# A gated-attention kernel: the depool product in three fp32r parts, and the rank masks moved ahead of the query product and the low parts

## The diff under test

The depool product is made in three fp32r parts. For that ScalarE rounds the scaled context and the decay weights, and GpSimd subtracts the rounded ones. The context tile has one buffer of 1024 columns in place of two, and its load waits for the low part of the tile before. The depooled rows lie in the buffer that also holds e1m, so their copy out of PSUM also waits for the users of e1m, and the residual is added into the x tile. The rank product goes from behind the gates to ahead of the query product, into bank 0, and VectorE makes both masks ahead of the low parts of the low-rank rows. The transposes of the low-rank rows no longer wait for the reading of the logits. The two halves of the state update swap their banks. In the prologue the weights are staged in other buffers, the value weights are loaded after the output weights have been split, and the state is cleared last.

```diff
-        ctx = sb("ctx", [P, 2, DG])
+        ctx = sb("ctx", [P, DG])
+        ctx_hi, ctx_lo = (sb(n, [P, D], F32R) for n in ("ctx_hi", "ctx_lo"))
...
-        depool = sb("depool", [P, D])
+        dep_hi, dep_lo = (sb(n, [P, P], F32R) for n in ("dep_hi", "dep_lo"))
...
-        resid = e1m
+        depool = e1m
...
+        def twice(eng, semaphore, tile, part):
+
+            if not isinstance(tile, int) or tile >= 0:
+                eng.wait_ge(semaphore, 2 * tile + part)
...
-                at(sp, s["resid_made"], t - 2)
+                at(sp, s["x1_made"], t - 2)
                 sp.dma_start(xs[:, par, :], x_rows[bass.ds(t * P, P), :]).then_inc(x_in[par], 16)
 
             def load_ctx(t, par):
-                at(sp, s["dep_made"], t - 2)
-                at(sp, s["ctx_sq"], t - 2)
+                twice(sp, s["lo_split"], t - 1, 1)
                 row = sp.value_load(first_row[0:1, bass.ds(t, 1)], min_val=0, max_val=B * PLEN - P)
-                sp.dma_start(ctx[:, par, :], ctx_rows[bass.ds(row, P), :]).then_inc(ctx_loaded[par], 16)
+                sp.dma_start(ctx[:, :], ctx_rows[bass.ds(row, P), :]).then_inc(ctx_loaded[par], 16)
 
...
-            pool.wait_ge(s["wo_split"], KC)
-            g.memset(state[:, :, :, :], 0.0)
-            g.memset(depool_last[:, :], 0.0).then_inc(s["zeroed"], 1)
             for n, (stage, hi, lo) in enumerate(zip(w_stage, (wq_hi, wk_hi, wv_hi), (wq_lo, wk_lo, wv_lo))):
                 for k in range(KC):
                     pool.wait_ge(s["weights_rounded"], n * KC + k + 2)
                     g.tensor_tensor(lo[:, k, :], stage[k][:, :], hi[:, k, :].bitcast(F32), ALU.subtract).then_inc(s["weights_split"], 1)
+            pool.wait_ge(s["weights_split"], 3 * KC)
+            g.memset(state[:, :, :, :], 0.0)
+            g.memset(depool_last[:, :], 0.0).then_inc(s["zeroed"], 1)
...
-                    g.tensor_tensor(xs[:, pa, :], xs[:, pa, :], b_in_s[:, :], ALU.add).then_inc(s["xb_made"], 1)
+                    g.tensor_tensor(xs[:, pa, :], xs[:, pa, :], b_in_s[:, :], ALU.add).then_inc(s["ctx_scaled"], 1)
                 if live(a):
                     at(pool, s["ctx_sq"], a)
-                    g.tensor_tensor(ctx[:, pa, 0:D], ctx[:, pa, 0:D], g_init_s[:, :], ALU.mult).then_inc(s["ctx_scaled"], 1)
+                    g.tensor_tensor(ctx[:, 0:D], ctx[:, 0:D], g_init_s[:, :], ALU.mult).then_inc(s["ctx_scaled"], 1)
+                    twice(pool, s["hi_rounded"], a, 1)
+                    at(pool, s["dep_made"], a - 1)
+                    g.tensor_tensor(ctx_lo[:, :], ctx[:, 0:D], ctx_hi[:, :].bitcast(F32), ALU.subtract).then_inc(s["lo_split"], 1)
...
+                    twice(pool, s["hi_rounded"], a, 2)
+                    g.tensor_tensor(dep_lo[:, :], w_depool[:, :], dep_hi[:, :].bitcast(F32), ALU.subtract).then_inc(s["lo_split"], 1)
...
-                    at(pool, s["kt1_made"], a - 1)
-                    dense_rows(pool, a - 1)
-                    at(pool, s["x1_made"], a - 1)
-                    at(pool, s["xb_made"], a)
-                    g.tensor_tensor(resid[:, :], depool[:, :], xs[:, pa, :], ALU.add).then_inc(s["resid_made"], 1)
+                    twice(pool, s["ctx_scaled"], a, 1)
+                    g.tensor_tensor(xs[:, pa, :], depool[:, :], xs[:, pa, :], ALU.add).then_inc(s["resid_made"], 1)
...
+                    twice(act, s["ctx_scaled"], a, 2)
+                    at(act, s["dep_made"], a - 1)
+                    sc.copy(ctx_hi[:, :], ctx[:, 0:D]).then_inc(s["hi_rounded"], 1)
...
+                    at(act, s["dep_w_made"], a)
+                    at(act, s["dep_made"], a - 1)
+                    sc.copy(dep_hi[:, :], w_depool[:, :]).then_inc(s["hi_rounded"], 1)
...
+                    act.wait_ge(s["dep_moved"], 16 * b + 16)
...
                     at(pe, s["low_out"], b)
-                    at(pe, s["l_read"], b)
                     at(pe, s["res_made"], b - 2)
                     for h in range(3):
                         last = te.transpose(bank[2][:, h * P:(h + 1) * P], low_tok[:, h * P:(h + 1) * P], ident[:, :])
                     last.then_inc(s["low_turned"], 1)
+                    at(pe, s["rank_made"], b)
+                    mm(bank[0][:, 0:P], ones_b[:, :], rank_diag[:, :], start=True, stop=True).then_inc(s["same_made"], 1)
                     at(pe, s["x1_made"], b)
                     for k in range(KC):
                         last = times(bank[7][:, :], xn_hi, xn_lo, wq_hi, wq_lo, k)
                     last.then_inc(s["q1_made"], 1)
 
                     at(pe, s["low_copied"], b)
+                    at(pe, s["l_read"], b)
+                    at(pe, s["same_used"], b)
                     gates().then_inc(s["z_made"], 1)
-                    at(pe, s["rank_made"], b)
-                    at(pe, s["a1_masked"], b - 1)
-                    mm(bank[6][:, P:2 * P], ones_b[:, :], rank_diag[:, :], start=True, stop=True).then_inc(s["same_made"], 1)
                     at(pe, s["dist_made"], b + 1)
                     for k in range(KC):
                         last = keys(k)
                     last.then_inc(s["k1_made"], 1)
-                    at(pe, s["same_used"], b)
+                    at(pe, s["a1_masked"], b - 1)
                     up().then_inc(s["k2_made"], 1)
                 if live(c):
...
-                    at(pe, s["dep_w_made"], a)
-                    at(pe, s["ctx_scaled"], a)
+                    twice(pe, s["hi_rounded"], a, 1)
+                    twice(pe, s["hi_rounded"], a, 2)
+                    twice(pe, s["lo_split"], a, 1)
+                    twice(pe, s["lo_split"], a, 2)
                     at(pe, s["dep_copied"], a - 1)
-                    mm(bank[4][:, :], w_depool[:, :], ctx[:, pa, 0:D], start=True, stop=True).then_inc(s["dep_made"], 1)
-                if live(c):
-
-                    for bk, prs, made in ((6, (0, 1), s["kv0_made"]), (5, (2, 3), s["kv1_made"])):
+                    mm(bank[4][:, :], dep_hi[:, :], ctx_hi[:, :], start=True, stop=False)
+                    mm(bank[4][:, :], dep_hi[:, :], ctx_lo[:, :], start=False, stop=False)
+                    mm(bank[4][:, :], dep_lo[:, :], ctx_hi[:, :], start=False, stop=True).then_inc(s["dep_made"], 1)
+                if live(c):
+
+                    for bk, prs, made in ((5, (0, 1), s["kv0_made"]), (6, (2, 3), s["kv1_made"])):
...
-                    at(pe, s["kv1_added"], b - 1)
+                    at(pe, s["kv0_added"], b - 1)
                     turn(5, e2p).then_inc(s["q2_turned"], 1)
...
+                    at(dve, s["same_made"], b)
+                    at(dve, s["a2_masked"], b - 2)
+                    at(dve, s["gt2_made"], b - 1)
+                    ve.scalar_tensor_tensor(mask2[:, pb, :], bank[0][:, 0:P], l_best[:, 0:1], triu[:, :], ALU.is_equal, ALU.mult)
+                    ve.scalar_tensor_tensor(cum_mat2[:, :], bank[0][:, 0:P], l_best[:, 0:1], cum_mat1[:, :].bitcast(F32),
+                                            ALU.is_equal, ALU.mult).then_inc(s["same_used"], 1)
                     at(dve, s["low_turned"], b)
                     at(dve, s["k2_made"], b - 1)
                     at(dve, s["z_made"], b - 1)
...
                     ve.tensor_scalar(gate_l[:, :, :], pair_z[:, :, :], -1.0, 87.0, ALU.mult, ALU.min).then_inc(s["z_neg"], 1)
                     at(dve, s["x1_moved"], b)
                     ve.tensor_scalar(sig[:, :], bank[2][:, :], -1.0, 87.0, ALU.mult, ALU.min).then_inc(s["g_neg"], 1)
-                    at(dve, s["same_made"], b)
-                    at(dve, s["a2_masked"], b - 2)
-                    at(dve, s["gt2_made"], b - 1)
-                    ve.scalar_tensor_tensor(mask2[:, pb, :], bank[6][:, P:2 * P], l_best[:, 0:1], triu[:, :], ALU.is_equal, ALU.mult)
-                    ve.scalar_tensor_tensor(cum_mat2[:, :], bank[6][:, P:2 * P], l_best[:, 0:1], cum_mat1[:, :].bitcast(F32),
-                                            ALU.is_equal, ALU.mult).then_inc(s["same_used"], 1)
...
+                    at(dve, s["kt1_made"], b)
+                    dense_rows(dve, b)
...
-                    ve.scalar_tensor_tensor(x1[:, :], bank[7][:, :], rs_a[:, 0:1], resid[:, :], ALU.mult,
+                    ve.scalar_tensor_tensor(x1[:, :], bank[7][:, :], rs_a[:, 0:1], xs[:, pa, :], ALU.mult,
```

More of the change, by code:

```diff
@@ L210, in xattn_ffn @@
         hi_no = scratch[1][:, 3, 0:NCOL]
-        w_stage = [[depool, q2, q1, k1], [x1, e1p, e1m, e2p], [o, e2m, q1_t[:, :, :].rearrange("p a t -> p (a t)"), k2_exp]]
+        w_in_t = [o, e2m, q1_t[:, :, :].rearrange("p a t -> p (a t)"), k2_exp]
         wo_rows = [xs[:, 1, :], depool_last[:, :], *(state[:, :, :, :].rearrange("p a s d -> p (a s d)")[:, j * D:(j + 1) * D] for j in range(2))]
+        w_stage = [[ctx[:, 0:D], q2, q1, k1], [x1, e1p, e1m, e2p], wo_rows]
         w_low = kt1[:, :, :].rearrange("p a n -> p (a n)").rearrange("p (c n) -> p c n", c=KC)
```

(66 more changed lines are left out.)

12 lines of the change are left out of this document (7 added, 5 removed).

## What the kernel has to compute

```python
# block 1, xattn, on h = layernorm(x)
h = einsum('bld,ed->ble', rmsnorm(h, g_res), W_in) + b_in
hp = rmsnorm(ctx, g_init)[..., :512]
s = scan over p of  s_p = a * s_(p-1) + b * hp_p          # a = exp(-dt), dt = -log(-expm1(-0.001))
x = x + s[b, plug(b, t)] + h                              # plug: boundaries seen so far, less one
# block 2, ffn, on y = layernorm(x)
q1, k1, v = y @ Wq * scale, y @ Wk, y @ Wv
q2, k2 = y @ Wqa @ Wqb * scale, softmax_per_head(y @ Wka @ Wkb)
gk1, gk2 = log_sigmoid(y @ Wg1a @ Wg1b + bg1) / 16, log_sigmoid(y @ Wg2a @ Wg2b + bg2) / 16
e = softmax(y @ We); mask = one_hot(top1(e)); fac = e * mask
o = gla(q1, k1, v, gk1) + sum over experts of gla(q2*fac_e, k2*fac_e, v, gk2*mask_e)
g = y @ Wga @ Wgb
x = x + (o * rsqrt(mean_per_head(o*o) + 1e-5) * norm_w * g * sigmoid(g)) @ Wo
```

## Baseline

| | |
|---|---|
| median of 3 runs | 2269.05 us (2265.47 to 2271.85) |
| the profiled execution's own time | 2271.72 us |
| its span | 2270.0 us |
| TensorE (PE) busy | 2197.9 us, 97% |
| TensorE weight loads (PEld) busy | 1662.0 us, 73% |
| VectorE (DVE) busy | 1988.9 us, 88% |
| ScalarE (ACT) busy | 1364.6 us, 60% |
| GpSimd (POOL) busy | 1089.4 us, 48% |
| mean granted clock of TensorE | 0.986 of full speed |
| chain that ended last | PE 95%, DVE 3% |
| SyncE's queue: context tile | 64 transfers of 512 KB, 3.6 us to landing |
| SyncE's queue: depool's last row to all partitions | 64 transfers of 256 KB, 11.2 us to landing |

### Profiler output for the unedited kernel

One profiled execution on the slowest core, in us unless ns is written; L12 is line 12 of the kernel. 1 busy time (PEld: TensorE's weight loads), 2 busy tenths in 40 slices (PEclk: granted clock), 3 DMA queues, 4 the chain that ended last, 5 costly groups with the idle time before them and its releaser, 6 DMA issues.

```text
span 2270.0 us, 49193 instructions
## 1 busy us (share of the span) xinstructions
PE 2197.9 (97%) x15855; PEld 1662.0 (73%) x15855; DVE 1988.9 (88%) x4440; ACT 1364.6 (60%) x2719; POOL 1089.4 (48%) x888
## 2 busy tenths in 40 slices
PE   5499999999999999999999999999999999999997
PEld 3377777777777777777777777777777777777775
DVE  5788988988988988898898898898898889889885
ACT  1466666665665665665666666666565566566653
POOL 4544544545444544544554454544554454455442
PEclk9699999999999999999999999999999999999998
DMA  4233233233233223323323323323322332332330
GB/s 127 42 43 36 37 46 44 27 45 46 26 44 46 27 43 46 28 42 46 33 37 46 40 31 45 46 25 44 46 26 43 46 27 42 46 29 41 46 19 10
DMA packets 51186, 91.52 MB, mean 40 GB/s; under 512 B 15252, under 2 KB 15348, under 8 KB 51160
## 3 DMA queue, kind: packets, MB, share of 16 engines
q1 hardware_dynamic: 46112, 89.60, 31.5%
q10 hardware_dynamic: 5048, 1.59, 0.3%
HBM read 57.22 MB, written 16.78 MB: 33 GB/s over the span
## 4 chain that ended last, share of the span: by engine, by line
PE 95%; DVE 3%; issue 0%; ACTq 0%; POOL 0%; ACT 0%; DMA 0%; POOLq 0%; DVEq 0%
PE pair_r L752 11%; PE pair_r L754 10%; PE pair_r L753 10%; PE pair_a L767 6%; PE pair_a L904 5%; PE pair_o L746 4%; PE pair_o L962 3%; PE pair_r L790 3%; PE pair_r L746 3%; PE pair_o L775 3%; PE pair_o L782 3%; PE pair_o L963 3%; PE pair_o L966 3%; PE pair_a L798 3%; PE pair_o L805 2%; PE pair_o L897 2%
## 5 line engine op out<-in xcount | busy, mean ns | idle before, releaser
L467 POOL TENSOR_TENSOR gate_lo<-gate_l,gate_hi 128x512 fp32r<-128x512 f32 x128 | 163.9, 1303 | 301.7 <-ACT gate_hi L615 301.7
L453 POOL TENSOR_TENSOR rs_a<-var_a,minus_half 128x2 f32<-128x2 f32 x64 | 45.0, 704 | 385.1 <-DVE var_a L1129 385.1
L573 ACT CAST xhat_hi<-pair_o 128x512 fp32r<-128x512 f32 x64 | 37.4, 585 | 234.4 <-PE pair_o L746 234.4
L657 ACT ACTIVATE v_e<-pair_r,onehot_rs 128x512 f32<-128x512 f32 x256 | 155.0, 689 | 14.5 <-PE pair_a L904 13.3
L499 POOL TENSOR_TENSOR state<-state,dec_first 128x1280 f32<-128x1280 f32 x64 | 149.4, 2335 | 14.0 <-DVE dec_first L1314 9.8
L475 POOL TENSOR_TENSOR kt<-k,e1m 128x512 f32<-128x512 f32 x64 | 83.8, 1310 | 136.2 <-ACT e1m L635 136.2
L597 ACT ACTIVATE gate_l<-gate_l 128x1024 f32<-128x1024 f32 x64 | 67.9, 1061 | 110.2 <-DVE gate_l L1163 110.2
L485 POOL TENSOR_TENSOR o_rs<-o_var,minus_half 128x8 f32<-128x8 f32 x64 | 128.7, 2010 | 6.9
L483 POOL TENSOR_TENSOR o<-o,g_silu 128x512 f32<-128x512 f32 x64 | 81.9, 1279 | 100.8 <-ACT q L649 100.8
L904 PE MATMUL pair_a<-v_e,kt 128*64 128x256 f32 x1024 | 125.4, 387 | 3.5 <-DVE o L1231 3.5
L904 PEld LDWEIGHTS pair_a<-v_e,kt 128*64 128x64 f32 x1024 | 68.0, 137 | 79.0 <-issue 47.6
(11 more groups left out here) (382 smaller groups left out, 7766.4 us busy)
## 6 DMA issues: line engine op xcount, KB each, us to landing
ctx<-in_ctx SPq DMA_DIRECT2D x64, 512.0 KB, 3.6
xs<-in_x SPq DMA_DIRECT2D x64, 256.0 KB, 3.7
depool_last<-depool SPq DMA_DIRECT2D x64, 256.0 KB, 11.2
out<-x_late SPq DMA_DIRECT2D x64, 256.0 KB, 2.2
k<-e1m SPq DMA_DIRECT2D x128, 2.0 KB, 1.7
ctx<-in_L_xattn_W_in SPq DMA_DIRECT2D x1, 1024.0 KB, 6.3
k<-gate_l SPq DMA_DIRECT2D x64, 2.0 KB, 1.7
q<-in_L_ffn_Wq SPq DMA_DIRECT2D x2, 256.0 KB, 7.6
```

The source lines that it names most:

```text
L467: g.tensor_tensor(gate_lo[:, z, :], gate_l[:, z, :], gate_hi[:, z, :].bitcast(F32), ALU.subtract).then_inc(s[lo], 1)
L657: last = sc.mul(v_e[:, e, :], bank[3][:, :], onehot_rs[:, e:e + 1])
```

## Timing with the edit

New time over old: 1.0128, so slower.

The changed kernel takes 2296.6 us (median of 4 runs, 2296.12 to 2298.91) against 2268.4 us before (now the median of 4 runs too, 2265.47 to 2271.85). The ratio is 1.0128, with a 95% interval of 1.0116 to 1.0141: slower by 28 us. TensorE's granted clock is 0.989 against 0.986, so the clock doesn't explain the loss.

The account below looks back on a forecast made before the run. TensorE was taken to bound the kernel, busy 97%. A stall of about 0.5 us a tile less 0.25 us saved gave +0.25 us, 16 us, plus 1 to 2 us prologue: about 2286, taken as 2284 us, range 2258 to 2300.

Parts of the forecast that it names:

- the order of the masks on VectorE: VectorE: two mask operations, 0.26 us each, ahead of the negated gates start these, Exp and Ln 0.52 us later.
- a little was absorbed: Whole kernel: part of the delay may be absorbed, so 2284 us was taken in place of about 2286 us.
- the saving: TensorE's depool: three fp32r products make 0.70 us where the f32 product takes 0.95, 0.25 us a tile less.
- GpSimd's new subtractions: GpSimd: the added subtractions fit into its idle time, as ScalarE's added casts fit into ScalarE's; no cost counted.
- TensorE's new wait at the value product: TensorE's value product has no slack for VectorE's sums coming 0.5 us later, so it stalls about 0.5 us a tile.
- Moving the rank product itself: TensorE's product of ones and rank diagonal: about neutral, saving some switching later but perhaps waiting for the rank diagonal.
- The second wait of the depool copy: Depool copy: its added wait, for the row transfers, lands before it is needed; no cost counted.
- The prologue: Before the loop: 1 to 2 us more, as the clearing of the state comes last.

## Looking back

### Why the prediction was right about the direction and half of the size

The prediction said 2284 us, 16 us slower, in a range of 2258 to 2300; the kernel took 2296.6 us, 28 us slower (ratio 1.0128, interval 1.0116 to 1.0141).

The main cause, as the prediction named it, is the order of the masks on VectorE. The two mask operations stand ahead of the negated gates (the gate rows made ready for ScalarE's Exp), which then start 0.51 us later: 6.51 in place of 6.00 us from the start of VectorE's work on the low-rank rows. ScalarE's Exp and Ln hang on them, and VectorE's gate subtraction hangs on the Ln. Before, both engines met there to within 0.03 us; afterwards VectorE waited, and the subtraction came 0.50 us later. The order of VectorE's stream carries this to its sum over the first half of the attention outputs and to TensorE's value product, which came 0.46 us later and had no slack before. With only the masks and the rank product moved and the depool left in f32, the kernel took 2293.9 us against 2266.2 us: 27.7 us of the 28, or, by the mean period of the loop, 0.42 of the 0.49 us a tile. In that kernel VectorE idled 0.57 us before the gate subtraction. That step held, in mechanism and in size, and a little was absorbed, as the prediction had allowed when it rounded its sum down.

The step that failed is the saving: the prediction took 0.25 us a tile off for three fp32r products in place of one f32 product. Measured from the last value product to the group behind the depool, the changed kernel took 1.25 us where the kernel before took 1.18, so the term was +0.07 and not -0.25. Two things were missed. First, the term counted starts of products at a steady pitch of 0.23 us. The change over to the f32 group behind them takes 0.32 us, so even at best 0.16 us are saved, as the kernel with the masks put back and with few waits ahead of the depool shows (0.79 us from the first depool product to that group, against 0.95). Secondly, the first depool weight load came late. VectorE's full sum of the attention outputs, which it waits for, ended at the same point as before, but the load followed it after 0.40 us and not 0.06. In between TensorE's sequencer worked through four records of waits and register arithmetic (waits on the rounded and split parts, whose work was long done); in the kernel before it had none there. The first depool product came 0.39 us after the last value product had started, not 0.23, and the second followed after 0.30 us. With the masks put back and GpSimd's new subtraction out of VectorE's way, a kernel in which the four waits for rounded and split parts were cut to one, and that one put ahead of the wait for the full sum, had its load drawn ahead again and went from 2271.5 to 2259.4 us. The Trainium skill, in "TensorE: Matmul & The Clock Gate", section "Step-by-step: what each phase is for", says that TensorE pulls weight loads ahead of matmuls in flight; the trace agrees where no wait stands between (0.23 us ahead) and shows 0.04 us ahead behind the waits. Whether the number of the waits, their place, or the arithmetic for their values (2 * tile + part, in a register) makes the delay wasn't taken apart: two of the four records are register operations and two are waits, and they follow each other at about 0.1 us.

With what was measured in place of the failed term the sum reads: 0.46 us at the value product and 0.07 us at the depool, 0.53 us a tile. The period of the loop grew by 0.50 us (33.60 and 33.73 to 34.02 and 34.30), which over 62 tiles is 31 us. The measured 28 us are less. The profiled executions, whose spans differ by 27 us, show one reason: in the kernel before, the granted clock fell already in the next-to-last step (0.90 there, against 1.00 in the changed kernel), which then took 35.16 us in place of 31.94.

A second step failed without showing in the time: the prediction said that GpSimd's new subtractions fit into its idle time. They fit GpSimd's, but not VectorE's. The subtraction that makes the context's low part (ctx_lo, 1.30 us) runs while VectorE reaches z_half, an operation of eight columns with two SBUF inputs, which then takes 0.54 us in place of 0.22 and ends with ctx_lo. With the masks put back this cost 8.7 us: 2280.2 us, and 2271.5 us once the subtraction was moved behind the gate ones; the loop's period accounts for 6 of them. In the changed kernel the same move gave nothing (2295.5 against 2296.6 us), as VectorE has to wait for ScalarE's Ln there anyway. The two delays run side by side, and the longer one, the masks', counts. The Trainium skill, in "SBUF — State Buffer", section "Who interferes with whom", says that a VectorE instruction with two SBUF inputs contends with a GpSimd instruction that reads SBUF, as its second input comes through the shared read interface. The trace agrees: z_half ended within some hundredths of a microsecond of ctx_lo, and took 0.22 us again when ctx_lo ran at another time.

The prediction put TensorE's new wait at the value product. The trace shows most of it earlier: the key product starts 0.67 us behind the last gate product, because it waits for VectorE's distances, which the masks also push back. The prediction had missed that wait. Yet it doesn't set the time: with the distances made 1.1 us earlier the key product started 0.35 us earlier and the kernel took 2294.9 us, the same, because TensorE then stood at the value product.

Moving the rank product itself was called about neutral. No run moves it without the masks; in the trace of the changed kernel the query product, which now stands behind it, starts 0.05 to 0.11 us later (1.83 and 1.89 in place of 1.78 and 1.76), which is small against the 0.51 us of the masks. The second wait of the depool copy, for the row transfers, was to be over before it is needed, and VectorE indeed has no idle time ahead of that copy. The prologue was said to take 1 to 2 us more. VectorE's work on the low-rank rows of the first tile starts at 95.2 us against 95.1 before, so no loss shows; but the same point lies between 92.8 and 96.3 us over all eight profiled kernels, and one trace each can't settle 1 us.

### What to carry to other kernels

An operation that is moved ahead on a busy engine costs its own length to everything that it passes; look for the one that another engine's chain hangs on, here the negated gates that ScalarE's Exp and Ln wait for, and check that the engine has other work while that chain runs. The largest wait in the trace may only stand in front of the binding one, so ask which wait appears when it is removed. When a product is cut into cheaper parts, count the waits that the new operands bring, put them ahead of the wait that comes last, and check when the helpers on GpSimd read SBUF.

### What the runs showed of the hardware

- A change of order and number of waits ahead of one weight load was worth 12 us over 64 tiles (2271.5 to 2259.4 us), or about 0.2 us each time. Except for the full sum, all of them were for work long done. Standing behind the wait for the sum, they put the load 0.41 us behind the sum's end, with four records of TensorE's sequencer between; ahead of it, and fewer, 0.05 us with none.
- An fp32r product of 128x512 follows another after 0.23 us, and an f32 one, two matmul records in the trace, takes 0.95 us to the next group. But the first product of the f32 group behind the depool comes 0.32 us after the last fp32r one, so three parts save 0.16 us and not 0.25.
- An operation of eight columns on VectorE took 0.54 us in place of 0.22 beside a GpSimd subtraction that reads SBUF; in the changed kernel its median was 0.60 us and its longest 1.30 us.
- The granted clock was 1.00 from 200 to 2200 us in both kernels. In the next-to-last step it was 0.90 before the change and 1.00 after, and that step took 35.16 and 31.94 us: one profiled span can differ from another by 3 us through its last steps alone.
